# A macaron block: the attention's normalisation applied on GpSimd, VectorE's other applications spread over three products

## The diff under test

In groups 1 to 3 of the first part, GpSimd applies the attention's normalisation, tiles 0 and 1 after its subtraction m = 1, tiles 2 and 3 after m = 2; it signals on a semaphore of its own, `xn_attn_ready`. VectorE raises `xn_ready` instead of applying, and waits for GpSimd's tiles before it overwrites the means. GpSimd's group loop over this part is written out in place of a hardware loop. In every group without `this` (the first group of the first part, and the second part), VectorE applies tile 0 after its multiply m = 2, tiles 1 and 2 after m = 3 and tile 3 after m = 4, where all four came after m = 2.

```diff
+SHARES = ((0,), (1, 2), (3,))
...
             def rsqrt(n):
                 pool.wait_ge(var_ready, n + 1 + LEAD)
                 nc.gpsimd.tensor_tensor(rstd[:, :], var_eps[:, :], minus_half[:, :], ALU.pow).then_inc(rstd_ready, 1)
 
-            def ffn(f, this=None, following=None):
+            def apply_attn(n, g, tiles):
+
+                if 0 in tiles:
+                    pool.wait_ge(rstd_ready, n + 1 + LEAD)
+                    pool.wait_ge(xnT_ready, (n - 1) * DC + LEAD)
+                for k in tiles:
+                    nc.gpsimd.tensor_scalar(xn_attn[:, k, :], res_tile((g - 1) * GT + k, 1), mean_var[:, k, 0:1], rstd[:, k:k + 1],
+                                            ALU.subtract, ALU.mult).then_inc(xn_attn_ready, 1)
+
+            def ffn(f, this=None, following=None, g=None):
...
                     if m == 0 and this is not None:
                         rsqrt(this)
+                    elif m in (1, 2) and this is not None:
+                        apply_attn(this, g, range(2 * m - 2, 2 * m))
                     if m == (3 if this is not None else 0) and following is not None:
                         rsqrt(following)
...
-                with pool.Fori(1, GROUPS - 1) as g:
-                    ffn(f + g, ln + g * 2, ln + g * 2 + 1)
-                ffn(f + GROUPS - 1, ln + 2 * GROUPS - 2, None)
+                for g in range(1, GROUPS - 1):
+                    ffn(f + g, ln + g * 2, ln + g * 2 + 1, g)
+                ffn(f + GROUPS - 1, ln + 2 * GROUPS - 2, None, GROUPS - 1)
...
-            def ln_apply(n, g, xn, turned):
-                dve.wait_ge(rstd_ready, n + 1 + LEAD)
-                dve.wait_ge(xnT_ready, turned * DC + LEAD)
-                for k in range(GT):
+            def ln_apply(n, g, xn, turned, tiles=range(GT)):
+                if 0 in tiles:
+                    dve.wait_ge(rstd_ready, n + 1 + LEAD)
+                    dve.wait_ge(xnT_ready, turned * DC + LEAD)
+                for k in tiles:
                     nc.vector.tensor_scalar(xn[:, k, :], res_tile(g * GT + k, 1), mean_var[:, k, 0:1], rstd[:, k:k + 1],
                                             ALU.subtract, ALU.mult).then_inc(xn_ready, 1)
...
                         elif m == 2:
-                            ln_apply(this, g - 1, xn_attn, this - 1)
+                            dve.sem_inc(xn_ready, GT)
...
                         elif step == 1:
+                            if this is not None:
+                                dve.wait_ge(xn_attn_ready, attn_call * GT + GT + LEAD)
                             ln_var(following)
-                        elif step == 2:
-                            ln_apply(following, g + 1 if then is None else then, xn_first, following - 1 if this is not None else following)
+                        elif step == 2 and this is not None:
+                            ln_apply(following, g + 1 if then is None else then, xn_first, following - 1)
+                        elif step >= 2 and this is None:
+                            if step < 5:
+                                ln_apply(following, g + 1 if then is None else then, xn_first, following, SHARES[step - 2])
...
                 if kept is not None:
                     pe.wait_ge(lnT_kept, kept * DC + LEAD)
-                pe.wait_ge(xn_ready, n * GT + GT + LEAD)
+                if attn_call is not None:
+                    pe.wait_ge(xn_attn_ready, attn_call * GT + GT + LEAD)
+                else:
+                    pe.wait_ge(xn_ready, n * GT + GT + LEAD)
```

More of the change, by code:

```diff
@@ L364, in macaron_block @@
         xn_ready = sem("xn_ready")
+        xn_attn_ready = sem("xn_attn_ready")
         xnT_ready = sem("xnT_ready")
@@ L480, in _ @@
             nc.gpsimd.tensor_scalar(wk_cols, wk_cols, float(DH) ** -0.5, None, ALU.mult).then_inc(key_scaled, 1)
-            for loop_sem in (rstd_ready, h_lo_ready, stage_lo, rot_ready, added):
+            for loop_sem in (rstd_ready, h_lo_ready, stage_lo, rot_ready, added, xn_attn_ready):
                 pool.sem_inc(loop_sem, LEAD)
@@ L713, in keep_lo, with ffn @@
                                             ALU.subtract).then_inc(lo_ready, 1)
-            def ffn(f, g, this=None, following=None, loaded=None, meanwhile=None, then=None, between={}):
+            def ffn(f, g, this=None, following=None, loaded=None, meanwhile=None, then=None, between={}, attn_call=None):
                 for m in range(HC):
@@ L851, in _ @@
                 with dve.Fori(1, GROUPS - 1) as g:
-                    ffn(f + g, g, ln + g * 2, ln + g * 2 + 1, (b * GROUPS + g) * 16 + 32)
+                    ffn(f + g, g, ln + g * 2, ln + g * 2 + 1, (b * GROUPS + g) * 16 + 32, attn_call=b * (GROUPS - 1) + g - 1)
                 ffn(f + GROUPS - 1, GROUPS - 1, ln + 2 * GROUPS - 2, meanwhile=lambda: attention(plan_first, b, 0, early=True))
@@ L902, in _, with turn_xn @@
             pe.wait_ge(wT_kept, 9)
-            def turn_xn(n, xn, kept=None):
+            def turn_xn(n, xn, kept=None, attn_call=None):
                 if kept is not None:
                     pe.wait_ge(lnT_kept, kept * DC + LEAD)
-                pe.wait_ge(xn_ready, n * GT + GT + LEAD)
+                if attn_call is not None:
+                    pe.wait_ge(xn_attn_ready, attn_call * GT + GT + LEAD)
+                else:
+                    pe.wait_ge(xn_ready, n * GT + GT + LEAD)
                 for c in range(DC):
@@ L912, in turn_xn, with ffn @@
                     last.then_inc(xnT_ready, 1)
-            def ffn(f, this=None, following=None, kept=None, meanwhile=None, between={}):
+            def ffn(f, this=None, following=None, kept=None, meanwhile=None, between={}, attn_call=None):
                 pe.wait_ge(hi_ready, f * DC + DC + LEAD)
@@ L928, in ffn @@
                 if this is not None:
-                    turn_xn(this, xn_attn)
+                    turn_xn(this, xn_attn, attn_call=attn_call)
                 elif following is not None:
@@ L1069, in _ @@
                 with pe.Fori(1, GROUPS - 1) as g:
-                    ffn(f + g, ln + g * 2, ln + g * 2 + 1, b * GROUPS + g)
-                ffn(f + GROUPS - 1, ln + 2 * GROUPS - 2, meanwhile=lambda: attention(plan_first, b, 0, early=True))
+                    ffn(f + g, ln + g * 2, ln + g * 2 + 1, b * GROUPS + g, attn_call=b * (GROUPS - 1) + g - 1)
+                ffn(f + GROUPS - 1, ln + 2 * GROUPS - 2, meanwhile=lambda: attention(plan_first, b, 0, early=True),
+                    attn_call=(b + 1) * (GROUPS - 1) - 1)
                 attention(plan_first, b, 0, early=False)
```

## The computation

```python
def _layernorm(x, axis=-1, eps=1e-05):
    m = jnp.mean(x, axis=axis, keepdims=True)
    v = jnp.var(x, axis=axis, keepdims=True)
    return (x - m) / jnp.sqrt(v + eps)

# feed-forward: 256 -> 768 -> 256, weights are int32 times 1/127
gate = jnp.einsum('bsd,hd->bsh', x, wg)
up = jnp.einsum('bsd,hd->bsh', x, wu)
h = jax.nn.silu(gate) * up
return jnp.einsum('bsh,dh->bsd', h, wd)

# attention: 16 query heads, 4 key/value heads of 64, rotary, causal softmax

x = x + 0.5 * _L0_ffn_ref(_layernorm(x, axis=-1), ...)
x = x + _L0_attn_ref(_layernorm(x, axis=-1), ...)
x = x + 0.5 * _L0_ffn_ref(_layernorm(x, axis=-1), ...)
```

## The kernel as it stood

| | |
|---|---|
| median of 3 runs | 2414.09 us (2413.22 to 2414.69) |
| profiled execution | 2416.14 us, span 2414.3 us |
| TensorE matmul busy | 2328.3 us (96%) |
| VectorE busy | 1478.5 us (61%) |
| ScalarE busy | 1037.8 us (43%) |
| GpSimd busy | 1686.7 us (70%) |
| shares of the chain that ended last | PE 83%, issue 7%, POOL 5%, DVE 3%, ACT 1% |

### One profiled run, no edit

The page is one execution under the profiler, slowest core; times in us unless marked ns, Lnnn a source line. Parts: engine busy times, 40 slices in busy tenths (PEclk is TensorE's granted clock), DMA queues, the critical chain, the costliest instruction groups (busy, mean ns, idle before and its releaser), DMA issues.

```text
span 2414.3 us, 38730 instructions
## 1 busy us (share of the span) xinstructions
PE 2328.3 (96%) x12988; PEld 1679.1 (70%) x13092; DVE 1478.5 (61%) x3418; ACT 1037.8 (43%) x2124; POOL 1686.7 (70%) x1619
## 2 busy tenths in 40 slices
PE   7889999999999999999997999999999999999998
PEld 6667766776677667676786676667766776676667
DVE  5666656665566657664665766476656665576554
ACT  4344444444444444444444443444444444444434
POOL 5446886688776876687444568956985778677864
PEclk9989999999999999999999999999999999999999
DMA  4000000000000000000100000000000000000001
GB/s 135 1 1 1 1 1 1 1 1 1 1 1 1 1 1 1 1 1 1 50 20 1 1 1 1 1 1 1 1 1 1 1 1 1 1 1 1 1 1 36
DMA packets 11564, 16.80 MB, mean 7 GB/s; under 512 B 496, under 2 KB 10224, under 8 KB 11376
## 3 DMA queue, kind: packets, MB, share of 16 engines
q1 hardware_dynamic: 8448, 8.39, 1.1%
q0 software_dynamic: 1088, 3.67, 0.6%
q10 hardware_dynamic: 1840, 2.36, 0.3%
HBM read 10.22 MB, written 4.19 MB: 6 GB/s over the span
## 4 chain that ended last, share of the span: by engine, by line
PE 83%; issue 7%; POOL 5%; DVE 3%; ACT 1%; DMA 0%; POOLq 0%; DVEq 0%; ACTq 0%
PE bank L1024 20%; PE bank L1039 20%; PE bank L1012 12%; PE bank L1022 12%; PE bank L987 7%; PE bank L1059 5%; POOL split L492 3%; PE bank L998 3%; PE bank L1051 2%; PE bank L923 1%; PE bank L943 1%; POOL work L535 1%; DVE xn_first L705 1%; POOL rstd L486 1%; DMA work<-in_L_ffn_w_down 0%
## 5 line engine op out<-in xcount | busy, mean ns | idle before, releaser
L535 POOL TENSOR_TENSOR work<-work 128x512 f32<-128x512 f32 x960 | 1250.4, 1304 | 427.2 <-PE bank L1051 329.9
L650 ACT ACTIVATE work<-bank 128x512 f32<-128x512 f32 x1088 | 647.8, 599 | 660.7 <-PE bank L1024 497.2
L1024 PE MATMUL bank<-split 128*128 128x512 f32 x2176 | 679.9, 393 | 0.0
L799 DVE TENSOR_REDUCE chunk_max<-bank 128x1 f32<-128x512 f32 (+1 forms) x768 | 475.3, 642 | 263.9 <-PE bank L1012 259.2
L1039 PE MATMUL bank<-work,values 128*64 128x256 f32 x4352 | 529.7, 385 | 2.9 <-issue 2.6
L1022 PE MATMUL bank<-diag,ones_r 128*128 128x512 f32 x1088 | 476.7, 438 | 10.7 <-ACT values L610 5.2
L1024 PEld LDWEIGHTS bank<-split 128*128 128x128 f32 x2176 | 409.8, 188 | 80.6
L1039 PEld LDWEIGHTS bank<-work,values 128*64 128x64 f32 x4352 | 288.2, 136 | 204.0 <-issue 53.2
L1012 PE MATMUL bank<-split 128*128 128x512 f32 (+2 forms) x1280 | 419.3, 398 | 2.0 <-DVE chunk_max L802 2.0
L802 DVE CUSTOM_DVE_ANT_0 bank<-bank,causal 128x384 f32<-128x384 f32 (+3 forms) x512 | 284.2, 563 | 117.8 <-PE bank L1012 113.3
L1012 PEld LDWEIGHTS bank<-split 128*128 128x128 f32 x1280 | 236.4, 191 | 74.6 <-issue 29.8
(11 more groups left out here) (76 smaller groups left out, 2116.7 us busy)
## 6 DMA issues: line engine op xcount, KB each, us to landing
res<-in_L_attn_hidden_states SPq DMA_DIRECT2D x8, 512.0 KB, 3.8
out<-res SPq DMA_DIRECT2D x8, 512.0 KB, 2.9
wqkv<-in_L_attn_Wq POOLq DMA_DIRECT2D x2, 512.0 KB, 8.8
wout<-in_L_attn_Wo POOLq DMA_DIRECT2D x4, 256.0 KB, 11.1
work<-in_L_ffn_w_gate ACTq DMA_DIRECT2D x1, 768.0 KB, 4.8
work<-in_L_ffn_w_up ACTq DMA_DIRECT2D x1, 768.0 KB, 7.8
work<-in_L_ffn_w_down ACTq DMA_DIRECT2D x1, 768.0 KB, 11.9
cos_t<-rope_cos POOLq DMA_DIRECT2D x1, 512.0 KB, 13.9
```

Of the source, the lines that this page charges most:

```text
L535: nc.gpsimd.tensor_tensor(row_acc[:, u % 2, :], probsT[:, i % P_SLOTS, :], other, ALU.add).then_inc(added, 1)
L650: nc.scalar.activation(probsT[:, i % P_SLOTS, :], ring_bank[plan.bank(s)][:, :], ACT.Exp).then_inc(exp_done, 1)
L799: nc.vector.tensor_reduce(cell, src, AX_X, ALU.max).then_inc(ring_emptied["dve"], 1)
L1024: last = nc.tensor.matmul(sb_, keys[:, part, j * P:(j + 1) * P], queries[:, :, u * P:(u + 1) * P], start=False, stop=(part == 1 and j < u))
```

## Timing with the edit

About level: a run takes 0.37% more time than it did.

The changed kernel took 2424.43 us (median, 2421.05 to 2425.34), the kernel before on the same chip 2414.89 us: a ratio of 1.0037, 95% interval 1.0026 to 1.0047, so 9.5 us slower. The profiled executions differ by less (spans 2414.3 and 2421.0 us), as they lie 1.5 us under the changed kernel's median and 1.3 us over the other's.

The account below looks back on a forecast made before the run. The prediction took TensorE to bound the kernel; -8 us from spreading VectorE's applications and +1.8 us from GpSimd's made about -6 us, so 2408.5 us, 8 times in 10 between 2403.5 and 2416.

Parts of the forecast that it names:

- the price of one application on GpSimd: In groups 1 to 3 of the first part, each of GpSimd's four added applications takes 0.75 us, 3 us a group.
- GpSimd's applications: In the first part, they end four groups 0.35 us later and the two last ones 0.2 us later: +1.8 us.
- How the length reaches the end: GpSimd's late last subtractions delay VectorE's application and TensorE's transposes: group end 0.35 us later in four groups, 0.2 in two.
- The way to the other side: First part: an application costs 1.1 us, six groups end 1.8 us later, +11 us; 2420 us; chance of slower 0.14.
- The spreading: Shorter TensorE waits: 1.0 us in each of seven second-part groups, 0.5 us in each batch's first group, together -8 us.
- The sum: Over the whole kernel, -8 us from spreading and +1.8 us from GpSimd's applications, about -6 us: 2408.5 us.

## Review

### Why the prediction was wrong

The main cause: GpSimd's `tensor_scalar` that subtracts the mean and multiplies by the reciprocal root takes 1.22 us on 128x256 float32, and the groups in which GpSimd applies have no room for four of them. With a 0.61 us multiply in its place, which leaves the mean out, and all else kept, the kernel took 2404.34 us instead of 2424.43 us, 20.1 us less.

- **The step that failed is the price of one application on GpSimd.** GpSimd's applications were forecast at +1.8 us; they cost 18.5 us, the changed kernel's 2424.43 us less the 2405.94 us with VectorE's applications spread alone. The price was 0.75 us, taken from a `tensor_tensor` of the same shape, which is another instruction. Measured in this one place, a `tensor_tensor` multiply took 0.61 us, a `tensor_scalar` with one operation 0.93 us, with two 1.22 us.

- **How the length reaches the end was nearly right.** In the first part, group 1 took 20.90, 22.26 and 23.45 us with the three forms. Four applications are 2.44 us longer in the last form than in the first, and the group 2.55 us: every microsecond comes through. Read off between the first two forms, 0.75 us gives an estimate of 20.90 + (0.75 - 0.61) / (0.93 - 0.61) x 1.36 = 21.5 us, 0.35 us over the 21.15 us of before, just what was forecast for that price in four groups. In the first part's last group of each batch the same estimate gives 0.6 us, where 0.2 us was forecast. GpSimd's subtractions behind the applications and the two buffers of `h32` make the chain; VectorE's freed time buys nothing, as its multiplies wait 1.6 to 3.0 us for a subtraction to end.

- **The way to the other side was named and given too little weight.** The prediction priced an application at 1.1 us, half of the 2.21 us of GpSimd's scaling of 128x512, and said 2420 us. That row was the only `tensor_scalar` on GpSimd, so the nearest in kind, though it ran partly beside a VectorE cast. It should have been the central case. The Trainium skill, in "GPSIMD Engine Reference", section "Elementwise — side-by-side cycle accounting", tells that GpSimd works off elements in a software loop, and gives `tensor_tensor` about 2.6 cycles an element: an estimate of 0.55 us for 256 columns at 1.2 GHz, plus the dispatch. The trace agrees for that instruction (0.61 us), and shows twice as much for the one the change uses.

- **A cost that the prediction didn't have: TensorE's clock, 4.5 us.** In each of the six groups in which GpSimd applies, TensorE waits 2.85 to 2.87 us for it. In batch 0 the granted clock fell behind all three waits: it read 0.66 in 80 to 85 us and 0.50 in 105 to 110 us, where 0.50 is the lower level, 1.2 GHz, and both read 1.00 before. In batch 1 it read 1.00 behind the first two and fell at the third. In groups 1 and 2 the fall cost nothing: 23.45 and 23.44 us with it, 23.46 and 23.45 us without. In the last group the attention's first projections follow the wait: eight matmuls took 5.46 us instead of 2.82 in batch 0, and from them to the projections behind the down product passed 13.01 and 11.97 us in the two batches instead of 10.27 and 10.24, 4.5 us together. With waits of 1.7 us, in the kernel whose application on GpSimd has one arithmetic operation, the clock read 1.00 there and this stage took 10.25 us. The Trainium skill's "TensorE: Matmul & The Clock Gate", section "Why this matters for your kernels", warns that a long idle gap between bursts of matmuls sends the engine back to the lower rate; this trace agrees at four of the six waits. The clock isn't the main part: of the changed kernel's six executions, the one with a mean granted clock of 0.992 still took 2421.05 us, the others, at 0.987 to 0.988, 2422.90 to 2425.34 us.

- **The parts of GpSimd's cost.** In the profiled executions of the kernel before and of the changed one, groups 1 and 2 of both batches grew by 9.2 us, the last groups up to their first projections by 5.2 us, and from there by the clock's 4.5 us: 18.9 us, beside the 18.5 us by the medians.

- **The spreading was forecast at -8 us, and it gave -9.0, with some luck in the size.** With VectorE's applications spread and nothing else changed, the kernel took 2405.94 us against 2414.96. The forecast kept about 1.0 us of TensorE's wait for the late multiply in each of the seven groups of the second parts that prepare a following one; in the changed kernel they became 0.95 to 1.11 us shorter, 7.5 us together. The step held: this wait, 9.4 us in all, went, and the transposes' waits for the last application, 2.8 and 2.6 us, took some back. But that leaves 4.0 us. Another 1.8 us came from the down products' waits for ScalarE's rounding, which the forecast didn't have, and some 1.7 us stand in no recorded wait. The two first groups gained 1.96 and 0.93 us where 0.5 each was forecast. About 1 us of the 1.96 is the clock's at the kernel's start and not the spreading's: in 25 to 30 us it read 0.62 before and 0.88 in the changed kernel, and two kernels with the same spreading and a clock of 0.59 and 0.65 there took 20.42 and 20.56 us in this group, against 21.32 us before and 19.36 us in the changed kernel.

- **The sum was also rounded up.** -8 + 1.8 = -6.2 us under 2414.09 us is 2407.9 us, and the forecast said 2408.5; that changes nothing in the outcome.

- **The written-out GpSimd loop costs nothing that shows.** The kernel of 2404.34 us has it, and the attention behind took 1025.98 us there, 1026.74 us before.

### What to carry to other kernels

Price an operation by a row of the same instruction, with the same number of arithmetic steps, and only then by shape: on GpSimd, three ways to scale the same tile differed by a factor of two. Before moving work to an engine with a low busy share, look whether another engine waits for it inside the stretch; here each microsecond of GpSimd's went straight into the group. A wait of TensorE can cost more than its length when the clock falls with it: here 4.5 us in the two last groups, where TensorE's own matmuls follow without a further wait for GpSimd, and nothing in two others, where it waited for other engines again behind it.

### What the runs showed of the hardware

- GpSimd on 128x256 float32: `tensor_tensor` multiply with one operand broadcast along the row 613 ns, `tensor_scalar` with one per-partition operand 926 ns, with two 1222 ns.
- TensorE's granted clock fell from 1.00 to 0.50 at four of the changed kernel's six waits of 2.85 to 2.87 us, at all six such waits of the kernel with GpSimd's applications and no spreading, and at none of the six waits of 1.7 us in the same place. The length of one wait doesn't tell by itself: in the kernel before, at the attention's start, the clock read 0.60 in 120 to 125 us, where TensorE's longest wait was 1.97 us.
- A VectorE application took 0.40 us alone (399 ns at the least) and 1.27 us when it started beside a running GpSimd subtraction; it then ended about 0.15 us behind the end of that subtraction, in the changed kernel as before. One that had started first, at 2371.83 us, took 0.40 us though a subtraction began at 2372.01. The Trainium skill's "SBUF — State Buffer", section "SBUF: two separate sides", puts this to a port pair that VectorE and GpSimd share and one holds for a whole instruction; the trace agrees with that reading.
